# Two regions zeroed during the first attention, keys staged and masks computed at other points, and matmuls on constants in TensorE's waits

## What was changed

The DMA that fills the second region with zeros is issued right behind the first. GpSimd stages the keys of units 0 and 1 as soon as their chunk of keys is there, ahead of its wait for the queries; the bias is added later. `windows()` and `guides()` run on VectorE when the last unit's scores of `attention(0)` are done, and ScalarE's exponential of them behind its part of `attention(0)`. `keep_clock(bank, n)` issues n bf16 matmuls (128x128 by 128x512) on constants whose result nobody reads: 18 behind the first unit's scores of each attention, 5 at each of the last two turns, 18 behind each attention but the second, 28 ahead of the first mixture and 36 ahead of the second one's experts, after a semaphore that GpSimd raises seven scatters before its last.

```diff
--- before.py
+++ after.py
@@ -363,6 +363,7 @@
         counted = sem("counted")
         score_act = sem("score_act")
         scattered = sem("scattered")
+        nearly_out = sem("nearly_out")
         experts_loaded = sem("experts_loaded")
         tiles_loaded = [sem(f"tiles_loaded{i}") for i in range(2)]
         rows_out = [sem(f"rows_out{i}") for i in range(2)]
@@ -486,7 +487,8 @@
             sp.wait_ge(rows_moved, 16 * DELTA_ROWS)
             sp.dma_start(dl[:, 1, :], a["L3_ffn_b1"]).then_inc(b_loaded, 16)
             sp.dma_start(b2l[:, 1, :], a["L3_ffn_b2"]).then_inc(b_loaded, 16)
-            zero_rows(0)
+            for m in range(2):
+                zero_rows(m)
 
             sp.wait_ge(sim_step, 12)
             sp.wait_ge(sim_pool, 6)
@@ -498,8 +500,6 @@
                 for h in range(2):
                     sp.dma_start(class_l[32 * r + h:32 * r + h + 1, :].rearrange("o (c k) -> o c k", c=CHUNKS),
                                  clsb[:, 3 + h, :]).then_inc(class_moved, 16)
-
-            zero_rows(1)
 
             sp.wait_ge(win_step, 7)
             sp.wait_ge(win_filled, 1)
@@ -588,11 +588,9 @@
                 wb = units_before[l]
                 pool.wait_ge(w_loaded, W_DMAS * 16)
 
-                pool.wait_ge(q_ready, CHUNKS * (l + 1))
-                pool.wait_ge(bo_ready, 1)
-                pool.wait_ge(k_ready, CHUNKS * (l + 1))
-                for u in range(UNITS):
+                def stage(u):
                     by_head = keys_by_head[u % 2]
+                    pool.wait_ge(k_ready, CHUNKS * l + u // 2 + 1)
 
                     wait_reuse(pool, scores_ready, wb + u - 1)
                     for h in range(2):
@@ -601,9 +599,22 @@
                             by_head[:, 2 * h:2 * h + 2, :, :],
                             KT[:, at:at + 2 * S].rearrange("p (b k) -> p b k", k=S).unsqueeze(2).broadcast_to([128, 2, HPR, S]),
                             head4.unsqueeze(1).unsqueeze(3).broadcast_to([128, 2, HPR, S]), ALU.mult).then_inc(staged, 1)
+
+                def add_bias(u):
                     t = 2 * u
                     pool.tensor_tensor(X[:, t:t + 2, :], X[:, t:t + 2, :], bo[:, l, :].unsqueeze(1).broadcast_to([128, 2, D]),
                                        ALU.add).then_inc(bo_added, 2)
+
+                stage(0)
+                stage(1)
+
+                pool.wait_ge(q_ready, CHUNKS * (l + 1))
+                pool.wait_ge(bo_ready, 1)
+                add_bias(0)
+                add_bias(1)
+                for u in range(2, UNITS):
+                    stage(u)
+                    add_bias(u)
 
             pool.tensor_copy(ident8[:, :], ident[0:CHUNKS, 0:CHUNKS]).then_inc(consts_ready, 1)
 
@@ -692,6 +703,8 @@
                     for t in range(8 * q, 8 * q + 8):
                         pool.indirect_dma_start(xs_dram[m][:, :], bass.IndirectOffsetOnAxis(dest[:, t:t + 1], 0),
                                                 rows_of_x[m][:, t, :], None).then_inc(scattered, 16)
+                        if m == 1 and t == TILES - 7:
+                            pool.sem_inc(nearly_out, 1)
 
 
                 def put_back(k, turn, u, live):
@@ -922,6 +935,9 @@
                         scores(u)
                         if masked and u == 0:
                             finish_registers()
+                    elif l == 0 and u == UNITS:
+                        windows()
+                        guides()
                     elif masked and u < UNITS + 2:
                         mix_registers(u - 2)
                     if 1 <= u <= UNITS:
@@ -1028,8 +1044,6 @@
                             bo[:, :, :].rearrange("p l d -> p (l d)"), ALU.add).then_inc(bo_ready, 1)
             norms(0)
             prepare(0, 0, tau_s)
-            windows()
-            guides()
             attention(0)
             norms(1)
             prepare_own()
@@ -1438,9 +1452,9 @@
             keys(0)
             rstds(0)
             prepare(0)
+            attention(0)
             act.wait_ge(gcol_step, 2)
             act.activation(gcols[:, 1, :], gcols[:, 1, :], ACT.Exp, scale=-1.0 / DEV_POW).then_inc(gauss_ready, 1)
-            attention(0)
             rstds(1)
             prepare(1)
             classes()
@@ -1570,6 +1584,12 @@
         @block.tensor
         def _(pe):
             pe.wait_ge(w0_loaded, 32)
+            as_bf16 = cst[:, 0:256].bitcast(BF16)
+
+            def keep_clock(bank, n):
+
+                for _ in range(n):
+                    pe.matmul(bank, as_bf16[:, 0:128], as_bf16, start=True, stop=True)
 
             def normalised(ln, k):
                 pe.wait_ge(xn_ready, TPC * (CHUNKS * ln + k + 1))
@@ -1661,8 +1681,6 @@
                 def turn(u, c):
                     n = wb + u
                     pe.wait_ge(exp_ready, 2 * n + c // 2 + 1)
-                    if masked and u == 0:
-                        pe.wait_ge(reg_masked, REG_STEPS)
 
                     wait_reuse(pe, p_evac, 4 * n + c - 1)
                     for r in range(RG):
@@ -1708,6 +1726,14 @@
                 for u in range(UNITS + 2):
                     if u < UNITS:
                         scores(u)
+                    if u == 0:
+                        if masked:
+                            pe.wait_ge(reg_masked, REG_STEPS)
+                        keep_clock(psO[1], 18)
+                    if u == UNITS:
+                        pe.wait_ge(shifted, 2 * (wb + UNITS))
+                    if u >= UNITS:
+                        keep_clock(psS[0], 5)
                     if u >= 2:
                         turn_outputs(u - 2)
                     if 1 <= u <= UNITS:
@@ -1722,6 +1748,8 @@
                         turn(u - 1, 3)
                         values(u - 1, 2)
                         values(u - 1, 3)
+                if l != 1:
+                    keep_clock(psS[0], 18)
 
             def turn_x(ln, k, u):
 
@@ -1814,6 +1842,9 @@
             def mixture(m):
                 ln, F, tiles, before = MOE[m]
                 pe.wait_ge(mw_loaded, 48)
+                if m == 0:
+                    pe.wait_ge(a_ready, CHUNKS)
+                    keep_clock(psP[0], 28)
                 one, scan = by_group(oh), by_group(rt[:, 2])
                 flat = lambda x, q: x[:, q].rearrange("p e t -> p (e t)")
                 so_far = lambda q: scan[:, q, :, 7:8]
@@ -1875,6 +1906,10 @@
                                                wv[:, at:at + 128], start=(j == 0), stop=(j == 1))
                         mm.then_inc(sh_out, 1)
 
+                if m == 1:
+                    pe.wait_ge(placed, GROUPS * 2)
+                    pe.wait_ge(nearly_out, 1)
+                    keep_clock(psP[1], 36)
                 if m == 0:
                     pe.wait_ge(placed, GROUPS)
                     pipeline(pe, CHUNKS, 2, 1, shared_step)
```

## What the kernel has to compute

```python
def reference(x, ctx_1024, condB_tau, fside_BxS2_0, condB_pt, _lenS2, ...):
    # x: (64, 64, 128) f32; B=64, S=64, D=128, 16 heads of 8
    x = x + L0_xcond(layernorm(x), ctx)    # cross attention, softmax((q.k * tau + delta) / sqrt(8))
    x = x + L0_ffn(layernorm(x))           # self attention under a mask of two classes of positions:
                                           # class = (similarity to a guide vector > 0.9);
                                           # the first 5 positions (registers) average both classes
    x = x + L1_xcond(layernorm(x), ctx)    # cross attention as in L0
    x = x + L1_ffn(layernorm(x))           # one shared matrix, gated by a capacity-limited router
    x = x + L2_xcond(ctx, layernorm(x))    # attention in a window of positions, times a Gaussian
    x = x + L2_ffn(layernorm(x))           # mixture of 8 experts (SwiGLU), the best one a token, and a shared one
    x = x + L3_xcond(layernorm(x), ctx)    # cross attention
    x = x + L3_ffn(layernorm(x))           # mixture of 8 experts (relu), the best one a token
    return x
```

## Baseline

| what | value |
|---|---|
| time, median of 3 (lowest to highest) | 1312.15 us (1307.74 to 1322.79) |
| profiled execution: its time, its span | 1314.34 us, 1312.4 us |
| busy: PE, DVE, ACT, POOL | 1030.6, 761.8, 571.1, 377.8 us |
| mean granted TensorE clock | 0.844 of full speed |
| zeroing DMAs (one issue each) | 17160.0 KB in 57.1 us, 17028.0 KB in 66.6 us |

### Profiler output for the unedited kernel

How to read it: one execution, slowest core, us unless ns; L and a number is a source line. 1 busy time by engine, 2 the same in 40 slices (tenths; PEclk the granted TensorE clock), 3 DMA queues, 4 the chain that set the end, 5 groups by cost and what they waited for, 6 DMA issues and landing times.

```text
span 1312.4 us, 32218 instructions
## 1 busy us (share of the span) xinstructions
PE 1030.6 (79%) x12416; PEld 741.8 (57%) x12417; DVE 761.8 (58%) x1587; ACT 571.1 (44%) x1072; POOL 377.8 (29%) x411
## 2 busy tenths in 40 slices
PE   5579978776999888997558739999479997549994
PEld 3357764554767646775437636555337776526662
DVE  5778855434788457885755524454668884223332
ACT  2556656422565445664465512233336664002221
POOL 3133403223232014342000062144333320633331
PEclk8889988865899788997779758999779995569997
DMA  7690000395000000004100011022200004111115
GB/s 205 204 332 6 3 2 1 111 282 148 2 2 2 2 1 2 3 2 145 29 1 1 1 49 33 19 65 59 70 1 2 2 2 129 45 41 45 44 38 142
DMA packets 80622, 74.66 MB, mean 57 GB/s; under 512 B 8112, under 2 KB 73840, under 8 KB 80496
## 3 DMA queue, kind: packets, MB, share of 16 engines
q1 hardware_dynamic: 75216, 63.10, 17.2%
q0 software_dynamic: 4608, 9.50, 2.2%
q10 hardware_dynamic: 672, 0.27, 0.1%
HBM read 26.00 MB, written 46.59 MB: 55 GB/s over the span
## 4 chain that ended last, share of the span: by engine, by line
PE 32%; issue 8%; DVE 6%; ACT 2%; another core or an unknown queue 2%; DMA 1%; SPq 1%; DVEq 0%; POOL 0%; ACTq 0%; POOLq 0%
PE ps_sc L1905 5%; PE ps_pt L1922 4%; PE psT L1684 2%; PE ps_sc L1915 2%; PE ps_sc L1863 2%; PE ps_pt L1670 2%; PE ps_sc L1656 1%; ACT P_t L1399 1%; DVE stats L778 1%; PE ps_pt L1874 1%; PE ps_sc L1907 1%; PE ps_sc L1788 1%; PE ps_pt L1846 1%; PE ps_pt L1588 1%
## 5 line engine op out<-in xcount | busy, mean ns | idle before, releaser
L1399 ACT ACTIVATE P_t<-ps_pt 128x512 f32<-128x512 f32 x256 | 146.7, 596 | 153.6 <-PE ps_pt L1670 147.2
L1684 PE MATMUL psT<-VB,P_t 128*64 128x18 f32 x4096 | 175.0, 220 | 24.0 <-ACT P_t L1399 17.7
L1684 PEld LDWEIGHTS psT<-VB,P_t 128*64 128x64 f32 x4096 | 149.9, 146 | 65.8 <-ACT P_t L1399 46.8
L875 DVE TENSOR_REDUCE mx<-ps_sc 128x16 f32<-128x1024 f32 x128 | 150.0, 1213 | 30.9 <-PE ps_sc L1656 30.9
L1670 PE MATMUL ps_pt<-cst,work 128*128 128x128 f32 x1024 | 162.2, 295 | 0.0
L884 DVE TENSOR_TENSOR work<-ps_sc,mx 128x1024 f32<-128x1024 f32 x128 | 150.0, 1213 | 0.0
L1384 ACT ACTIVATE work<-work 128x1024 f32<-128x1024 f32 x128 | 128.1, 1048 | 42.7 <-DVE work L884 42.5
L600 POOL TENSOR_TENSOR kbh<-KT,cst 128x512 f32<-128x512 f32 x64 | 65.2, 1041 | 262.9 <-DVE QT L855 147.7
L702 POOL DMA_INDIRECT ys_dram<-work,to_row x80 | 77.1, 964 | 177.0 <-ACT work L1554 141.8
L1670 PEld LDWEIGHTS ps_pt<-cst,work 128*128 128x128 f32 x1024 | 120.5, 149 | 6.9 <-issue 3.0
L600 POOL TENSOR_TENSOR rt<-KT,cst 128x512 f32<-128x512 f32 x64 | 65.2, 1041 | 132.4 <-PE ps_sc L1656 132.4
(11 more groups left out here) (296 smaller groups left out, 1787.5 us busy)
## 6 DMA issues: line engine op xcount, KB each, us to landing
xs_dram<-slots SPq DMA_DIRECT2D x1, 17160.0 KB, 57.1
xs_dram<-slots SPq DMA_DIRECT2D x1, 17028.0 KB, 66.6
QT<-ys_dram SPq DMA_DIRECT2D x8, 512.0 KB, 6.0
work<-xs_dram SPq DMA_DIRECT2D x40, 65.0 KB
work<-xs_dram SPq DMA_DIRECT2D x40, 64.5 KB
ctxT<-ctxT_in SPq DMA_DIRECT2D x4, 512.0 KB, 6.5
X<-x_in SPq DMA_DIRECT2D x4, 512.0 KB, 8.0
VB<-L_ffn_W1T_in SPq DMA_DIRECT2D x2, 1024.0 KB, 8.6
```

Source lines behind the costliest of these rows:

```text
L875: v.tensor_reduce(mx4[:, :, HPR * t:HPR * t + HPR], sc[:, :, HPR * t:HPR * t + HPR], AX.X, ALU.max).then_inc(max_ready, 1)
L1399: act.activation(P_t[:, 512 * c:512 * c + 512], ps_pt[:, 512 * (c % 2):512 * (c % 2) + 512], ACT.Copy).then_inc(p_evac, 1)
L1684: mm = pe.matmul(psT[64 * b:64 * b + 64, 144 * t + 18 * g:144 * t + 18 * g + 18], P_t[:, at:at + 64], VB[:, UNIT * u + 2 * t + b, g, :, :] ...
```

## Measured

Change in run time: -5.5%.

The changed kernel takes 1244.15 us (median of 10, 1232.27 to 1252.36) against 1313.22 us before (median of 10); the ratio is 0.9449, with an interval of 0.9405 to 0.9493. The ratio is taken over the faster group of executions alone (1252.36 us is not in it) and not from the two medians, whose quotient is 0.9474. The forecast was 1260 us. The mean granted clock rose from 0.844 to 0.923 of full speed.

A forecast was written before the change was run, and what follows sets the result against it. TensorE was taken to bound the long stages, slowed where the change acts by the second zeroing DMA and the lower clock; 17 + 6 + 8 + 9 + 8 + 8 - 4 = 52 us saved gave 1260 us, between 1238 and 1288.

The forecast's parts named there:

- The second zeroing DMA: Register steps: the transfer starves them of instructions; moved, about 55 us become 38, 17 saved; attention(0) is charged 4 us.
- The 6 us at the start of the second attention: Start of attention(1): with the second zeroing DMA moved behind the first, some 6 us are saved.
- The slow start of an attention: Attention(1) runs about 30 us fully busy at half clock; 8 us come back if matmuls on constants raise it.
- The ends and the rankings: Last units of four attentions: kept clock gives 2 us each, 8 us; rankings with both mixtures' first experts: 8 us together.
- The first experts of the second mixture: They begin at half clock; a kept clock there is part of 8 us shared with rankings and the first mixture's experts.
- Early keys and later masks: The three attention starts other than attention(1)'s: keys staged early and masks moved away gain 3 us each, together 9.
- The strongest rival: Transfer slows attention(0) by 25 us and more, constants outlast waits by 3 us in a dozen places; near 1330 us; slower: 0.03.

## Review

### Why the prediction came out near, and which of its terms were off

The forecast was 1260 us, 52 us faster; the kernel became 69 us faster (1313.22 to 1244.15 us, ratio 0.9449). The causes named were the right ones, but their sizes were not, and one term had the wrong condition. The forecast put 24 us on the matmuls on constants, 19 on the moved DMA and 9 on early keys and later masks; alone the first two saved about 34 and 29 us, and the third is worth some 8 with the constants there. So the forecast was low in its two main terms; it did not come out near because errors cancelled.

**The main cause is TensorE's clock, the moved DMA the second.** Without the matmuls on constants, every wait around them kept, the changed kernel took 1283.56 us, a ratio to before of 0.9833 (0.9771 to 0.9896) in place of 0.9449, and its mean granted clock was 0.853 in place of 0.923. So they are worth about 50 us in its company (44.9 by the profiled spans). With the second DMA put back in the changed kernel the ratio was 0.968 (0.9619 to 0.9741), about 30 us (18.8 by the spans). Added alone to the kernel before, the constants saved about 34 us (ratio 0.9738) and the move of the DMA about 29 us (1278.24 us, ratio 0.9777); these two cannot be told apart by their intervals.

**The second zeroing DMA: right in kind, too small in size.** The prediction said that it starves the dense register steps of instructions and hardly hurts an attention, and counted 17 us in the steps, 6 at the start of the second attention, less 4 in the first. With the DMA moved alone, the steps fell from 65.5 to 42.7 us, 22.8 us; the prediction had put their length at 55. Idle gaps of 1.1 to 4.1 us had come in the steps before, and where they were measured from gap to gap TensorE began 251 to 255 matmuls and weight loads, a block of 16 KB of program by the instruction queue's packets. Such a block took 6.7 to 8.2 us under the transfer and 4.1 to 4.2 us without. The gaps are 13.7 of the 22.8 us (16.4 us of idle time before, 2.7 after). The other 9.1 us are a loss that the prediction had no term for: in steps full of gaps the granted clock was 0.69, without the transfer 0.88, and the same matmuls took 45.12 and 36.06 us.

The 6 us at the start of the second attention were nearly right: from its first matmul to its first maximum it took 6.5 us before and 2.1 us with the DMA moved alone. But with the transfer in its old place and the constants there it took 2.7 us, so this loss does not come each time. The first attention, from its first to its last maximum, got 1.5 us longer with the move alone (107.3 to 108.8 us), and took 108.5 us in the changed kernel against 105.3 us with the DMA put back, 3.2 us; 4 were charged. With the same transfer under the second attention, that attention took 120.7 us against 120.8, and the kernel again a ratio of 0.9779. That the gaps are the fetch of the program is read from their spacing and from packets that start 2.3 to 2.7 us ahead of a gap's end; no run with a shorter program for the steps tried it.

**The slow start of an attention: this step failed.** The prediction saw one, at the second attention, and counted 8 us for it. It put no such term on the other three starts, which were quick in the one trace at hand. In the five profiled kernels without constants behind the first unit's scores, 7 of 20 starts ran two or three units at half clock (1.2 GHz), three of them in the changed kernel without any constants. A cross attention that starts with three such units loses 8.5 us: maxima 10.3, 11.5 and 8.0 us apart in place of 7.1. The granted clock went to half around all 20 of these starts; at 13 that stretch lasted 6.8 to 13.7 us, at the 7 slow ones 17 to 44 us. In the three kernels with these constants a slow start came at 1 of 12. The prediction should have priced it as a chance at every attention; that the kernel before showed it at one start and not at others was chance as far as the runs tell.

**The ends and the rankings: 16 us forecast, about 22 measured.** By their profiled executions, between the changed kernel and the same without constants, the stretches behind the four attentions differ by 1.2, 3.9, 4.4 and 3.4 us, together 12.9 where 8 were forecast; the two rankings by 3.1 and 3.6 us where 8 were forecast with the first experts; the register steps by 2.2 us. Inside the attentions the two kernels differ by 27.4 us, most of it the three slow starts of the kernel without constants. Yet with only the constants behind the first unit's scores left out, the kernel took 1249.76 us, 13 us more by the ratios and 7.4 by the spans, with one slow start of two units. So the constants at other places seem to make slow starts rarer too; no run separates that.

**The first experts of the second mixture: no gain.** The prediction let them start at full clock. TensorE's timeline of the changed kernel shows the 36 constants end 10.59 us before the expert's rows are there, and the first 512-column matmuls of the expert at 2.07 us, just as in the kernel before (first line):

```profile
1167.16 2.07 PE L1905 MATMUL ps_sc<-VB,kbh 128*128 x2 [0.26 <-DVE kbh L1289]
...
1072.34 9.69 PE L1592 MATMUL ps_sc<-cst 128*128 128x512 bf16 x35 [0.23 <-issue]
1092.62 0.45 PE L1932 MATMUL psT<-cst,work 128*128 128x128 f32 x1 [10.59 <-DMA work<-xs_dram]
...
1093.54 2.07 PE L1940 MATMUL ps_sc<-VB,kbh 128*128 x2 [0.26 <-DVE kbh L1303]
```

**Early keys and later masks: the stage gain is there, the time only with the clock.** The prediction gave them 3 us at each of three starts. Between the kernel before and the changed one without constants, the first attention's first maximum comes 6 us earlier (21.5 to 15.4 us behind the first turned rows), the last attention's 3 us (55.7 to 52.8 us behind its first key matmul). Yet with the DMA moved and no constants, staging and masks brought nothing that shows: the ratio was 0.9833 with them and 0.9777 without, and the profiled execution with them had three slow starts against one. With the constants and the DMA in its old place, the ratio was 0.968 with staging and masks and 0.9738 without, some 8 us, though the intervals overlap (19.3 us by the spans, 5 of them a slow start). With the masks left in place the constants ended 2.82 us before the first attention's next scores, and that start fell to half clock all the same.

**The strongest rival was wrong.** It said that the transfer would slow the first attention by 25 us, and that constants at half clock would outlast the waits. The first attention took 108.5 us with the transfer and 105.3 us without; there the later masks had cut the wait behind the first scores from 8.45 to 4.87 us, and the constants ran 3.83 us of it at full clock and left 0.88 us idle.

### What to carry to other kernels

Before placing a long transfer, compare the rate at which each stage begins instructions. Idle time put down to issue that comes back after the same number of instructions marks a stage that a full set of DMA engines slows (22.8 of 65.5 us here), while a stage with half that rate hid the same bytes at a cost of 0 to 3.2 us. Look also at the waits between stages of f32 work: behind one of 4.87 us the clock here stayed at half for some 30 us at some starts and came back in under 14 us at others. Matmuls on constants that fit into the wait went with quick starts at 11 of 12 places; at the twelfth, 2.82 us were left idle behind them, and before the second mixture's experts, 10.59 us, with nothing gained. So let them end close to the next work; how close is enough was not measured. Price a slow start as a chance at every place that has the wait, not only where one trace shows it.

### What the runs showed of the hardware that was not expected

- TensorE at half clock and 10.00 of 10.00 us busy did not get its clock back at once: in the kernel without constants it stayed at 0.50 from 470 to 490 us with that busy time, and came back in the window from 490 to 500 us (0.90). In the same run, behind the same wait of 4.87 us, `attention(3)` had it back within the unit, as TensorE's timeline shows. What decides between the two was not found.

```profile
947.90 0.61 PE L1669 MATMUL ps_sc<-delta_r,add_l 6*128 6x512 bf16 x4 [4.87 <-DVE work L897]
948.45 2.01 PE L1676 MATMUL ps_sc<-rt,QT 32*64 32x256 f32 x32
...
956.47 1.12 PE L1676 MATMUL ps_sc<-kbh,QT 32*64 32x256 f32 x32
```

  The Trainium skill (TensorE: Matmul & The Clock Gate, section What's actually happening) describes a default of half clock that activity releases. The fall in the wait of 4.87 us agrees; the late return, after 20 us and more of full busy time in this trace, does not, and here the measurement decides.
- With the DMA engines full TensorE idled 1.1 to 4.1 us once per 16 KB of program in the register steps, although the packets themselves took no longer than elsewhere: 0.9 to 1.2 us each there, 0.9 to 1.5 us in the changed kernel's steps without the transfer. Where the rest of the delay arises the traces do not show.
